# Expert rows through a transposing transfer into two operand buffers, with four banks for the down products

## What was changed

The transposes on TensorE, their PSUM bank, the copies by ScalarE and `hxb` go. The sync engine issues a transposing transfer from `hx` straight into `hfe`, which has two buffers now: experts 0 and 1 at the start of the stage, expert e + 2 once gate and up of expert e are done. The down products get both `prep` banks, four in all instead of three.

```diff
-        bkT = At[1]
-        Y = (U[0], U[1], A[0])
+        Y = U + A
...
-                hfe = ectx.enter_context(nc.sbuf_tensor("hfe", [P, DT * ACW], BF16))
-                hxb = ectx.enter_context(nc.sbuf_tensor("hxb", [P, ACW // P * D], BF16))
+                hfe = [ectx.enter_context(nc.sbuf_tensor(f"hfe{i}", [P, DT * ACW], BF16)) for i in range(2)]
...
                     if kind == "e":
-                        t.wait_ge(a_xT, TEW * (i + 1))
+                        t.wait_ge(ld_hx[i % 2], 16 * (i // 2 + 1))
...
-                                m = t.matmul(banks[half][:, 0:HC], q, hfe[:, o:o + HC],
+                                m = t.matmul(banks[half][:, 0:HC], q, hfe[i % 2][:, o:o + HC],
...
-                        if q >= 3:
-                            t.wait_ge(v_y, q - 2)
+                        if q >= 4:
+                            t.wait_ge(v_y, q - 3)
...
-                        if k + 2 < NB and BLK[k + 2][0] == "e":
-                            for r in range(TEW):
-                                if r * HALVES[k] // (TEW + 1) == h:
-                                    expert_rows(BLK[k + 2][1], r)
...
-                        for r in range(TEW):
-                            s_.wait_ge(p_xT, TEW * e + r + 1)
-                            s_.copy(ap(hfe, r * P, [[DT * ACW, P], [CAP, DT], [1, P]]),
-                                    ap(bkT, 0, [[1024, P], [P, DT], [1, P]])).then_inc(a_xT, 1)
-                        if e + 1 < NE:
-                            load_rows(e + 1)
...
+                def load_rows(e):
+
+                    sy.dma_start_transpose(ap(hfe[e % 2], 0, [[DT * ACW, P], [CAP, DT], [1, CAP]]),
+                                           ap(d_hx, e * CAP * D, [[D, CAP], [1, D]])).then_inc(ld_hx[e % 2], 16)
+
                 sy.dma_start(gb_bc[:, :], d_gb[:, :]).then_inc(ld_gb, 16)
                 for n in range(RING):
                     load_x2(n)
+                for e in range(2):
+                    load_rows(e)
...
                 for e in range(NE):
+                    if e + 2 < NE:
+                        sy.wait_ge(p_u2, DT * (NGR + e + 1))
+                        load_rows(e + 2)
                     for r in range(TEW):
```

More of the change, by code:

```diff
@@ L344, in build_program @@
         ld_d = [sem("ld_d0"), sem("ld_d1")]
-        ld_hx = sem("ld_hx")
+        ld_hx = [sem("ld_hx0"), sem("ld_hx1")]
         ld_x2 = [sem(f"ld_x2_{i}") for i in range(RING)]
@@ L350, in build_program @@
         st_out = sem("st_out")
-        p_xT, p_g2, p_u2, p_y = (sem("p_" + n) for n in ("xT", "gate", "up", "y"))
-        a_own, a_c, a_init, a_W0, a_xT, a_g2 = (sem("a_" + n) for n in ("own", "c", "init", "W0", "xT", "gate"))
+        p_g2, p_u2, p_y = (sem("p_" + n) for n in ("gate", "up", "y"))
+        a_own, a_c, a_init, a_W0, a_g2 = (sem("a_" + n) for n in ("own", "c", "init", "W0", "gate"))
         v_own, v_mod, v_flag, v_act, v_y, v_x3, v_z, v_out = (sem("v_" + n) for n in (
@@ L943, in gate_up @@
                         elif CAP <= 512:
-                            m = t.matmul(banks[n % 2][:, 0:CAP], q, hfe[:, ht * CAP:(ht + 1) * CAP],
+                            m = t.matmul(banks[n % 2][:, 0:CAP], q, hfe[i % 2][:, ht * CAP:(ht + 1) * CAP],
                                          start=(ht == 0), stop=(ht == DT - 1))
@@ L953, in moe @@
             def moe(t, flag_reg):
[L954 to L963, removed]
                 def down(k):
@@ L971, in down @@
                         q, r, hh = Y0[k] + h, h // 2, h % 2
-                        if q >= 3:
-                            t.wait_ge(v_y, q - 2)
+                        if q >= 4:
+                            t.wait_ge(v_y, q - 3)
                         for fj in range(DT):
-                            m = t.matmul(Y[q % 3][:, 0:512], act[k % 2][:, fj * ACW + r * P:fj * ACW + (r + 1) * P],
+                            m = t.matmul(Y[q % 4][:, 0:512], act[k % 2][:, fj * ACW + r * P:fj * ACW + (r + 1) * P],
                                          wD[u % 2][:, fj * D + hh * 512:fj * D + (hh + 1) * 512],
@@ L998, in beyond @@
                                     m = t.matmul(b[:, 0:rows], w[:, ht * D + fj * P:ht * D + (fj + 1) * P],
-                                                 hfe[:, ht * CAP:ht * CAP + rows], start=(ht == 0), stop=(ht == DT - 1))
+                                                 hfe[0][:, ht * CAP:ht * CAP + rows], start=(ht == 0), stop=(ht == DT - 1))
                                 m.then_inc(done, 1)
@@ L1149, in beyond @@
                             s_.activation(sgb[0][:, 0:rows], R[0][:, 0:rows], AF.Silu).then_inc(o_sg, 1)
[L1151 to L1162, removed]
                 for k in range(1, NB + 1):
@@ L1168, in scalar_moe @@
                     if k == 1:
-                        load_rows(0)
+                        s_.wait_ge(v_flag, 1)
                         s_.reg_load(flag_reg, flag[0:1, 0:1])
-                    if k + 1 < NB and BLK[k + 1][0] == "e":
-                        e = BLK[k + 1][1]
-                        for r in range(TEW):
-                            s_.wait_ge(p_xT, TEW * e + r + 1)
-                            s_.copy(ap(hfe, r * P, [[DT * ACW, P], [CAP, DT], [1, P]]),
-                                    ap(bkT, 0, [[1024, P], [P, DT], [1, P]])).then_inc(a_xT, 1)
-                        if e + 1 < NE:
-                            load_rows(e + 1)
                     if k == S1:
@@ L1490, in gated @@
                     v.wait_ge(p_y, q + 1)
-                    v.tensor_mul(dst, Y[q % 3][0:w, 0:512], gb_bc[0:w, hh * 512:(hh + 1) * 512]).then_inc(v_y, 1)
+                    v.tensor_mul(dst, Y[q % 4][0:w, 0:512], gb_bc[0:w, hh * 512:(hh + 1) * 512]).then_inc(v_y, 1)
                 def finish_block(k):
@@ L1838, in beyond @@
                             sy.wait_ge(o_u, DT * x)
-                        sy.dma_start_transpose(ap(hfe, 0, [[DT * ACW, P], [CAP, DT], [1, rows]]),
+                        sy.dma_start_transpose(ap(hfe[0], 0, [[DT * ACW, P], [CAP, DT], [1, rows]]),
                                                ap(d_hx, row0 * D, [[D, rows], [1, D]])).then_inc(o_hx, 16)
```

## The computation

```python
h = _layernorm(x) * (1 + cb) + sb
scores = softmax(xf @ router_w); topk_scores, topk_idx = top_k(scores, 2)
g = einsum('nh,ehf->enf', xf, gate_w)
u = einsum('nh,ehf->enf', xf, up_w)
y = einsum('enf,efh->enh', silu(g) * u, down_w)
routed = einsum('enh,ne->nh', y, combine)
shared = silu(xf @ shared_gate_w) * (xf @ shared_up_w) @ shared_down_w
x = x + gb * (shared + routed)
```

## The kernel as it stood

| | before |
|---|---|
| median of three runs | 1521.46 us |
| the profiled execution, its own time | 1520.1 us |
| its span, slowest core (core 0) | 1518.3 us |
| spans of even cores | 1510.1 to 1518.3 us, mean clock 0.965 to 0.969 |
| spans of odd cores | 1497.0 to 1499.9 us, mean clock 0.988 to 0.994 |
| TensorE busy | 1362.7 us (90%) |
| ScalarE busy | 390.0 us (26%), of it 40.5 us in 40 copies into `hfe` |
| VectorE busy | 693.6 us (46%) |
| bytes moved by DMA | 272.50 MB |

### One profiled run, no edit

The page is one execution under the profiler, slowest core; times in us unless marked ns, Lnnn a source line. Parts: engine busy times, 40 slices in busy tenths (PEclk is TensorE's granted clock), DMA queues, the critical chain, the costliest instruction groups (busy, mean ns, idle before and its releaser), DMA issues.

```text
span 1518.3 us, 22604 instructions; the slowest of 8 cores (1497.0 to 1518.3 us)
## 1 busy us (share of the span) xinstructions
PE 1362.7 (90%) x8207; PEld 747.3 (49%) x8207; DVE 693.6 (46%) x1166; ACT 390.0 (26%) x627; POOL 111.3 (7%) x124
## 2 busy tenths in 40 slices
PE   1656659999899899979999999999999999999997
PEld 0323324554444445534444666666666666444454
DVE  4446762854656647634333522222222222236775
ACT  2131223544435345433111212221221121111010
POOL 0000000101101011101100000000000000012220
PEclk9997879999999999989999999999999999999999
DMA  9886429676676522392962769989999996567663
GB/s 222 217 242 200 166 96 248 192 228 158 175 229 166 174 77 91 103 258 57 259 164 84 191 165 197 224 156 192 203 178 167 220 191 118 98 239 276 224 219 114
DMA packets 89739, 272.50 MB, mean 179 GB/s; under 512 B 7818, under 2 KB 7946, under 8 KB 83980
## 3 DMA queue, kind: packets, MB, share of 16 engines
q0 software_dynamic: 44624, 102.26, 35.1%
q1 hardware_dynamic: 33858, 117.98, 22.9%
q10 hardware_dynamic: 11130, 50.61, 12.0%
HBM read 277.14 MB, written 100.66 MB: 249 GB/s over the span
## 4 chain that ended last, share of the span: by engine, by line
PE 74%; DMA 14%; DVE 7%; issue 3%; ACT 1%; POOL 0%; DVEq 0%; ACTq 0%; POOLq 0%; SPq 0%
PE u L975 11%; PE up L949 9%; PE gate L949 9%; PE prep L714 7%; PE gate L941 7%; PE up L941 7%; PE prep L975 6%; DMA xb<-x 3%; PE u L873 2%; DMA ygb<-yx,sl 2%; DMA rw_bf<-rw 2%; DMA w0u<-suw 2%; DMA WT<-w0T 2%; PE up L805 2%; PE up L838 2%
## 5 line engine op out<-in xcount | busy, mean ns | idle before, releaser
L1483 DVE TENSOR_TENSOR act<-up,sgb 128x640 bf16<-128x640 f32 x64 | 52.8, 825 | 223.3 <-PE up L949 223.3
L1134 ACT ACTIVATE sgb<-gate 128x512 bf16<-128x512 f32 (+1 forms) x80 | 44.3, 554 | 292.1 <-PE gate L941 289.2
L1480 DVE TENSOR_TENSOR act<-up,sgb 128x512 bf16<-128x512 f32 (+1 forms) x80 | 50.9, 638 | 149.2 <-PE up L941 140.1
L1136 ACT ACTIVATE sgb<-gate 128x640 bf16<-128x640 f32 x64 | 45.1, 704 | 250.3 <-PE gate L949 250.3
L975 PE MATMUL u<-w1d,act 128*128 128x512 bf16 x408 | 94.6, 382 | 2.1 <-DVE tmpy L1491 2.1
L975 PE MATMUL u<-w0d,act 128*128 128x512 bf16 x408 | 93.8, 379 | 0.0
L873 PE MATMUL u<-Gsb,Ktk 128*128 128x512 bf16 x256 | 71.3, 395 | 23.8 <-DVE WT L1355 23.7
L714 PE MATMUL prep<-hft,s_thQ 128*128 128x512 bf16 (+1 forms) x320 | 72.0, 376 | 15.3 <-DVE b_f L1347 11.4
L1355 DVE TENSOR_TENSOR WT<-WT,u 128x512 f32<-128x512 f32 x128 | 81.6, 679 | 7.3 <-PE u L873 7.1
L1672 POOL DMA_INDIRECT hx<-h2m,sl x36 | 40.3, 1119 | 512.8 <-DVE sl L1463 366.2
L949 PE MATMUL up<-hfe,w1u 128*128 128x320 bf16 x512 | 74.8, 299 | 0.0
(11 more groups left out here) (257 smaller groups left out, 2207.0 us busy)
## 6 DMA issues: line engine op xcount, KB each, us to landing
hx<-zero ACTq DMA_DIRECT2D x4, 6656.0 KB
yx<-ring SPq DMA_DIRECT2D x40, 512.0 KB, 8.3
rowstg<-wmod SPq DMA_DIRECT2D x16, 1024.0 KB, 5.6
hx<-zero ACTq DMA_DIRECT2D x4, 2560.0 KB, 24.4
hxb<-hx ACTq DMA_DIRECT2D x8, 1280.0 KB, 20.9
x2b<-x SPq DMA_DIRECT2D x18, 512.0 KB, 5.6
x2s<-x2b SPq DMA_DIRECT2D x18, 512.0 KB, 7.0
ring<-x2s SPq DMA_DIRECT2D x18, 512.0 KB, 9.0
```

The lines of the kernel that those rows point to most:

```text
L1134: s_.activation(sgb[n % 2][:, 0:COLS[k]], R[n % 2][:, 0:COLS[k]], AF.Silu).then_inc(a_g2, 1)
L1136: s_.activation(ap(sgb[n % 2], 0, [[ACW, P], [HC, 2], [1, HC]]), ap(gate2, 0, [[1024, P], [512, 2], [1, HC]]), AF.Silu).then_inc(a_g2, 1)
L1480: v.tensor_mul(act[k % 2][:, fj * ACW:fj * ACW + COLS[k]], R[2 + n % 2][:, 0:COLS[k]], sgb[n % 2][:, 0:COLS[k]]).then_inc(v_act, 1)
L1483: v.tensor_mul(ap(act[k % 2], fj * ACW, [[DT * ACW, P], [HC, 2], [1, HC]]), ap(up2, 0, [[1024, P], [512, 2], [1, HC]]), ap(sgb[n % 2], 0, ...
```

## On the chip

New time over old: 1.0295, so slower.

The changed kernel takes 1565.03 us (median), the kernel before 1518.13 us beside it: a ratio of 1.0295 (95% interval 1.0264 to 1.0326), slower. The profiled execution took 1559.94 us, its slowest core 1558.4 us.

A forecast was written before the change was run, and what follows sets the result against it. The prediction took TensorE, busy for all 57.00 us of 57 in the experts' stage, as the bound; removing 18 us of transposes gave 1521.5 - 18 = 1503.5 us. It expected 1504 us, range 1494 to 1562.

The forecast's parts named there:

- The gain forecast: Experts' stage, down products: removing 40 transposed tiles of 0.45 us on a core with five per expert saves 18 us of TensorE time.
- a transfer two and a half times as slow as the plain one still arrives in time: Experts' row loads: plain ones took 20.9 us to land; slower transposing ones would still land within some 52 us of products.
- cover of 52 us: Products of one whole expert that hide each transfer: a down stage plus 35 us for gate and up, without the transposes.
- The cores that do this are also the slowest ones, so the end moves with them: Cores with five transposed tiles per expert are the slowest, so the kernel's end moves with the 18 us removed there.
- The other side: Experts' stage, DMA engines already full: transposing transfers push weight loads back, ending near 1561 us; slower by over 2%: 0.30.
- 32 us of slack: Weight loads in the experts' stage: about 72 - 39.6 us of slack, against 90 us of pushing back by six transfers.
- 1309 ns a tile and 52 us for forty: Row turning through the DMA crossbar: listed time per 128x128 tile, and the estimate for forty tiles taken singly.

## Afterwards

### Why the prediction was wrong

The forecast was 1504 us in a range of 1494 to 1562, most likely within 2% of the time before; the kernel took 1565.03 us, 2.95% more.

**The cause.** The transposing transfer moves an expert's rows as some 4,100 packets of 256 B a megabyte, and beside the weight loads, which fill the DMA engines (share 1.07), each of them shares the way with about one packet of 2 KB of weights: 3867 to 4139 of these passed during each of the three loads that TensorE waited for on core 3, the slowest. Such a load lands 59.1 to 66.7 us after its issue. An odd core needs one every 41 us (27.6 us of gate and up, 13.8 us of down products). TensorE so waits for rows on every odd core, 68.7 to 77.2 us in all. Shown both ways: plain transfers cut into pieces of 256 B, with nothing turned, took 1559.36 us and waited 74.2 us on core 3; plain transfers of whole rows, in the same place, took 1498.26 us and waited for no rows; pieces of 512 B, half as many packets, took 1501.81 us and waited for no rows on core 3; and with an eighth of six experts' weights the transposing transfer landed in 9.1 us, a plain one in 8.6 us.

**The gain forecast held.** It was put at 18 us, 40 tiles of 0.45 us of transposes on the path. With plain rows in place of the transposing transfer the kernel stood at 0.9869 of the time before (0.9836 to 0.9902), 20 us less. Core 2 shows both sides: it lost 24.5 us waiting for rows and still ended at 1508.4 us, 2.5 us earlier than before.

**The step that failed** is "a transfer two and a half times as slow as the plain one still arrives in time", with a cover of 52 us. The price was too low where it counted: the median of 44.6 us is 2.4 times the 18.8 us before on core 3, but the three loads that were waited for took 3.1 to 3.5 times as long, 59.1 to 66.7 us, more than the cover itself. The cover was wrong too. The 52 us are an even core's, with 640 rows an expert; an odd core, with 512, has a load to fetch every 41 us. A buffer is free there up to 55 us before its rows are needed (13.8, 27.6 and 13.8 us of products), but the queue had other transfers to send first, and these three loads were issued 39 to 40 us before. Putting the stores on another queue did not help core 3 (74.6 us of waits): four of its six loads then took 63.3 to 89.5 us.

**"The cores that do this are also the slowest ones, so the end moves with them"** failed too. The odd cores had some 20 us to spare (core 3: 1497.7 against 1518.3 us), and their DMA engines were the fuller (before, a share of 1.06 in the experts' stage against 0.94 to 0.95): up and down weights took 48 to 58 us to land on core 3, and TensorE already waited 4.5 to 6.7 us for weights on the odd cores. Core 3 went from 1497.7 to 1558.4 us: 72.7 us of waits for rows, less 6.7 us of waits for weights, less 14.4 us of transposes (32 tiles of 0.45 us), makes 51.6 of the 60.7 us. Most of the rest is the clock behind each wait: granted at 0.76, 0.85 and 0.76 in the 10 us behind the three, some 6 us by estimate.

**The other side was named with nearly its time and the wrong mechanism**, so its nearness is luck. It said 1561 us, because 15 us more of the DMA engines' time for each transfer would push the weights back against 32 us of slack. The weights came earlier (on core 3 `w0d` in 35.4 us in place of 54.3 us); the rows themselves came late. The slack was taken from a stage of 72 us that was not worked out, with an even core's landing time. It was also given only 0.30, as the price of a transfer that no trace had shown was left to a multiple of the plain one; the number of its packets was not asked for.

**The pages.** The prediction quoted the Trainium skill, "VectorE: DVE Perf Modes", The three transpose paths, for 1309 ns a tile and 52 us for forty. The runs disagree with tiles taken singly: 32 of them landed in 9.1 us. "Advanced Engine Details and Errata", X-Bar Transpose (TRN2), of the Trainium skill says that transposing transfers are as fast as regular ones: so it is alone (9.1 and 8.6 us), and not beside the weights (44.6 and 19.2 us, medians). "DMA: Bandwidth & Descriptors", Queues, rings and completion order, of the Trainium skill says that an engine serves its queues in turn, a packet at a time; small packets would then pay a large one's time for each of theirs. The counts agree, one packet of weights for one of the rows at 256 and at 512 B, in what the trace records as packets; the records do not name the engine, so the order on a single engine is not shown.

**Not explained** in full are cores 0 and 6, at 1544.8 and 1545.2 us: each waited 32 us for rows and 7 us more that the profile puts to nobody, about 39 us against the 18 us gained. Both vary from run to run: in two more runs core 0 took 1518.2 and 1536.7 us, core 6 1530.9 and 1491.2 us, and the slowest core was an odd one each time.

### What to carry to other kernels

Price a transfer by its packets and by what runs beside it, not by its bytes or its time alone: here the same megabyte landed in 9 us with little beside it, in 19 us as rows of 2 KB beside the weights, and in up to 67 us as packets of 256 B beside them. Ask how many packets of the other loads pass meanwhile: with one for each, 2,000 packets of rows fitted into an expert's 41 us and 4,100 did not. Compare that with the work of one period on the core that has the least of it, and look at that core's DMA share before moving work from TensorE, which was the bound on the slowest cores, to engines that were full on the others. Look at each load as well as at the median: 44.6 us stood for three loads of 35 to 40 us and three of 59 to 67. An earlier issue bought nothing on core 3 (74.6 us of waits against 72.7).

### What was not expected of the hardware

- The issue of a transposing transfer holds the engine that issues it: 32 to 45 us beside the weights, 6.4 to 8.0 us with an eighth of them, against 0.39 to 0.74 us for a plain one of whole rows of the same bytes. That engine's later transfers stand behind it. Plain pieces of 256 B do the same, 30 to 36 us for an expert's four of them.
- With little traffic, 4,100 packets of 256 B land within half a microsecond of the same bytes in whole rows (9.1 and 8.6 us).
- Beside the weights, pieces of 512 B cost the kernel almost nothing (1501.81 against 1498.26 us), and pieces of 256 B some 60 us (1559.36 us). In both a packet of rows goes with about one packet of weights, and it is the load of 4,100 packets that no longer fits into an expert's products.
